# Expert rows of a mixture-of-experts stage that carry their own scale, shift and probabilities, fetches that add into the residual, and parts of 8, 48 and 8 tiles

**Trace summary.** The page is one execution under the profiler, slowest core; times in us unless marked ns, Lnnn a source line. Parts: engine busy times, 40 slices in busy tenths (PEclk is TensorE's granted clock), DMA queues, the critical chain, the costliest instruction groups (busy, mean ns, idle before and its releaser), DMA issues. The chain is left out here.

```text
span 3630.2 us, 52929 instructions
## 1 busy us (share of the span) xinstructions
PE 3038.1 (84%) x17100; PEld 2123.8 (59%) x17101; DVE 1845.7 (51%) x3332; ACT 1003.7 (28%) x2234; POOL 966.0 (27%) x1048
## 2 busy tenths in 40 slices
PE   5998998999899378888887678776539999999994
PEld 2777677678578355555554334574516666666662
DVE  5355446436436699999996546335622222222222
ACT  1233234224234222222221223463202222222221
POOL 1001000000100244444442223224167254000885
PEclk9998998999899699999998779656869999999997
DMA  3000000000000240000000000002423222111333
GB/s 109 2 2 1 1 2 1 1 2 1 1 2 1 68 177 0 0 0 0 0 0 14 24 23 35 12 0 85 149 91 127 74 81 80 43 46 47 104 104 106
DMA packets 89578, 146.71 MB, mean 40 GB/s; under 512 B 12824, under 2 KB 67736, under 8 KB 89240
## 3 DMA queue, kind: packets, MB, share of 16 engines
q1 hardware_dynamic: 75400, 104.66, 8.6%
q0 software_dynamic: 14016, 39.86, 3.3%
HBM read 71.08 MB, written 73.40 MB: 40 GB/s over the span
## 5 line engine op out<-in xcount | busy, mean ns | idle before, releaser
L2085 PE MATMUL moe_ps<-moe_w,moe_xT 128*128 x1216 | 548.5, 594 | 1.7 <-ACT moe_xT L2113 1.7
L2133 DVE TENSOR_TENSOR moe_y<-moe_sg,moe_ps 128x512 f32<-128x512 f32 x152 | 104.6, 688 | 703.8 <-PE moe_ps L2085 668.5
L2085 PEld LDWEIGHTS moe_ps<-moe_w,moe_xT 128*128 128x128 f32 x1216 | 231.8, 191 | 228.9 <-issue 221.3
L1021 PE MATMUL ffn_ps_gu<-ffn_w_gu_T,ffn_xqT 128*128 128x352 f32 x1024 | 324.5, 471 | 2.9 <-DVE ffn_h L989 2.5
L2102 PE MATMUL moe_ps<-moe_w,moe_yT 128*128 x1216 | 287.6, 380 | 0.0
L323 POOL TENSOR_TENSOR x<-x,att_bo 128x256 f32 x64 | 46.2, 757 | 862.6 <-DVE att_xn L342 862.6
L1021 PEld LDWEIGHTS ffn_ps_gu<-ffn_w_gu_T,ffn_xqT 128*128 128x128 f32 x1024 | 192.0, 192 | 122.2 <-issue 25.4
L1977 POOL DMA_INDIRECT moe_ya<-rows_out,moe_pos x128 | 125.1, 977 | 467.9 <-issue 341.2
L2102 PEld LDWEIGHTS moe_ps<-moe_w,moe_yT 128*128 128x128 f32 x1216 | 219.5, 191 | 23.4
L1040 PE MATMUL ffn_ps_y<-ffn_w_d_T,ffn_hqT 128*128 128x256 f32 (+1 forms) x768 | 210.0, 420 | 5.4 <-ACT ffn_hqT L946 3.8
L964 POOL TENSOR_TENSOR ffn_ah<-ffn_ah,ffn_mh 128x704 f32<-128x704 f32 x64 | 107.1, 1674 | 397.0 <-DVE ffn_ah L781 397.0
(11 more groups left out here) (339 smaller groups left out, 5873.4 us busy)
## 6 DMA issues: line engine op xcount, KB each, us to landing
rows_in<-ffn_zeros SPq DMA_DIRECT2D x38, 512.0 KB, 5.2
moe_xi<-rows_in SPq DMA_DIRECT2D x152, 128.0 KB, 2.1
rows_out<-moe_yo SPq DMA_DIRECT2D x152, 128.0 KB
x<-in_hidden SPq DMA_DIRECT2D x8, 1024.0 KB, 11.9
gate_scratch<-ssm_gate SPq DMA_DIRECT2D x16, 512.0 KB, 2.6
ssm_gin<-gate_scratch SPq DMA_DIRECT2D x16, 512.0 KB, 4.1
moe_w<-in_w1T SPq DMA_DIRECT2D x2, 4096.0 KB, 20.1
out<-x POOLq DMA_DIRECT2D x12, 512.0 KB, 3.7
```

The source lines that it names most:

```text
L1021: ins = pe.matmul(ps_gu[:, n, 0:FF_HALF], xqT[:, slot, k * P:(k + 1) * P], w_gu_T[:, k, n * FF_HALF:(n + 1) * FF_HALF], start=(k == 0), st ...
L2085: ins = pe.matmul(ps[:, 1 + 2 * slot + half, :], xT4[:, slot, k * P:(k + 1) * P], w1[:, k, bass.ds(expert * (2 * INTER) + half * INTER, IN ...
L2133: dve.tensor_tensor(y[:, slot, :], sg[:, slot, :], ps[:, 2 + 2 * slot, :], ALU.mult).then_inc(s["y"], 1)
```

**Old kernel.**

| what | value |
|---|---|
| median of 3 runs | 3622.68 us (3622.62 to 3627.85) |
| profiled execution, its own time | 3631.97 us |
| its span in the trace | 3630.2 us |
| TensorE busy | 3038.1 us, 84% of the span |
| VectorE busy | 1845.7 us, 51% |
| ScalarE busy | 1003.7 us, 28% |
| GpSimd busy | 966.0 us, 27% |
| TensorE in 2650 to 2700 us | 7.52 us busy |
| TensorE in 2800 to 3500 us | 700.00 us busy, granted clock 1.00 |
| GpSimd in 2800 to 3500 us | 244.35 us busy |
| TensorE in 3600.00 to 3630.20 us | 0.00 us busy |
| median time to landing of a scatter, a fetch, an output of the end | 2.4, 2.8, 3.4 us |

**Computes.**

```python
def _L1_ffn_ref(hidden_states, w1, w2, router_w):
    x = hidden_states.reshape(-1, orig_shape[-1])            # 8192 tokens x 256
    probs = jax.nn.softmax(x @ router_w.T, axis=-1)          # 8 experts
    topk_w, sel = jax.lax.top_k(probs, 2)
    combine = (jax.nn.one_hot(sel, 8) * topk_w[..., None]).sum(axis=1)
    h = jnp.einsum('td,eid->tei', x, w1)                     # w1: 8 x 1024 x 256
    y = h[..., 512:] * jax.nn.silu(h[..., :512])
    return jnp.einsum('tei,ehi,te->th', y, w2, combine)      # w2: 8 x 256 x 512

x = x + _L1_ffn_ref(_layernorm(x), w1, w2, router_w)
```

**Patch.** The rows scattered are now the rows of x as they stand, 266 numbers wide: 256 of x, then the scale and shift of the layernorm and the eight probabilities, which VectorE copies beside x after the softmax. VectorE normalises each slot when it has been loaded (`arrive`). ScalarE reads the slot's expert, copies that expert's probability to `wrow`, and multiplies by it when it takes the slot's result out of PSUM. The fetches are indirect DMAs that add into x; the second fetch of a group of four tiles is issued when the group's first has landed, and the group's output after the second. The parts are 8, 48 and 8 tiles, with one slot fewer each (23, 103 and 23). The last part is collected by GpSimd in the same block as the others.

```diff
@@ -23,6 +23,9 @@
 FF_ROW_TILES = FF // FF_ROWS
 KF = -(-FF // P)
 
+EXPERTS = 8
+ROW_SCALE, ROW_SHIFT, ROW_PROBS = D, D + 1, D + 2
+ROW = D + 2 + EXPERTS
 ZERO_ROWS = 4
 
 
...
@@ -116,7 +119,8 @@
         def sb(name, shape, dt=F32):
             return ctx.enter_context(nc.sbuf_tensor(name, shape, dt))
 
-        self.x = sb("x", [P, TILES, D])
+        self.rows = sb("x", [P, TILES, ROW])
+        self.x = self.rows[:, :, 0:D]
         self.stats = sb("stats", [P, TILES, 6])
         self.rstd = sb("rstd", [P, TILES])
         self.shift = sb("shift", [P, TILES])
...
@@ -914,8 +918,9 @@
                 n = 0
                 for rows in to_clear:
                     for first in range(0, rows.shape[0], P * ZERO_ROWS):
-                        sp.dma_start(rows[first:first + P * ZERO_ROWS, :].rearrange("(p r) d -> p (r d)", p=P),
-                                     zeros[:]).then_inc(s["cleared"], 16)
+                        each = min(ZERO_ROWS, (rows.shape[0] - first) // P)
+                        sp.dma_start(rows[first:first + P * each, :].rearrange("(p r) d -> p (r d)", p=P),
+                                     zeros[:, 0:each * ROW]).then_inc(s["cleared"], 16)
                         n += 1
                 sp.wait_ge(s["cleared"], 16 * n)
 
...
@@ -1705,15 +1710,15 @@
                         ins.then_inc(s["dd"], 1)
 
 
-EXPERTS, INTER = 8, 512
+INTER = 512
 KI = INTER // P
 
 
-PART_TILES = (TILES // 4, TILES // 2, TILES // 4)
+PART_TILES = (TILES // 8, TILES - TILES // 4, TILES // 8)
 PARTS = len(PART_TILES)
 PART_FIRST = tuple(sum(PART_TILES[:part]) for part in range(PARTS))
 
-PART_SLOTS = tuple(2 * tiles + EXPERTS for tiles in PART_TILES)
+PART_SLOTS = tuple(2 * tiles + EXPERTS - 1 for tiles in PART_TILES)
 SLOT_FIRST = tuple(sum(PART_SLOTS[:part]) for part in range(PARTS))
 MOST_SLOTS = max(PART_SLOTS)
 SLOTS = sum(PART_SLOTS)
...
@@ -1882,6 +1887,9 @@
                     c.link(dve.tensor_reduce(mx[:], lg[:], X_AXIS, ALU.add))
                     c.link(dve.reciprocal(mx[:], mx[:]))
                     c.link(dve.tensor_tensor(lg[:], lg[:], of_token(mx), ALU.mult))
+                    dve.tensor_copy(sh.rows[:, :, ROW_PROBS:ROW], lg[:])
+                    dve.tensor_copy(sh.rows[:, :, ROW_SCALE:ROW_SCALE + 1], sh.rstd[:, :, None])
+                    c.link(dve.tensor_copy(sh.rows[:, :, ROW_SHIFT:ROW_SHIFT + 1], sh.shift[:, :, None]))
 
                     for n, one in ((0, one1), (1, one2)):
                         c.link(dve.tensor_reduce(weight[:, n, :], lg[:], X_AXIS, ALU.max))
...
@@ -1926,11 +1934,12 @@
                                                  small[:, 1, :, None, :].broadcast_to(square), ALU.mult))
                         c.link(dve.tensor_reduce(into, cross[:], X_AXIS, ALU.add))
 
-                    slots = (1, PARTS, MOST_SLOTS, E8)
-                    c.link(dve.tensor_tensor(cmp[:], slot_no[:, None, :, None].broadcast_to(slots),
-                                             small[0:1, 3, :, None, :].broadcast_to(slots), ALU.is_ge))
-                    c.link(dve.tensor_reduce(tef[:], cmp[:], X_AXIS, ALU.add))
                     for part in range(PARTS):
+                        of = (1, PART_SLOTS[part], E8)
+                        upto = slice(0, PART_SLOTS[part])
+                        c.link(dve.tensor_tensor(cmp[:, upto, :], slot_no[:, upto, None].broadcast_to(of),
+                                                 small[0:1, 3, part, None, :].broadcast_to(of), ALU.is_ge))
+                        c.link(dve.tensor_reduce(tef[:, part, upto], cmp[:, upto, :], X_AXIS, ALU.add))
                         c.link(dve.tensor_scalar(te[:, SLOT_FIRST[part]:SLOT_FIRST[part] + PART_SLOTS[part]],
                                                  tef[:, part, 0:PART_SLOTS[part]], E8 - 1.0, None, ALU.min))
 
...
@@ -1948,58 +1957,47 @@
                         c.link(dve.tensor_reduce(idx[:], ca[:], X_AXIS, ALU.add))
                         c.link(dve.tensor_copy(pos[:, n, :], idx[:]))
 
-        SC = 4
-        xr = ctx.enter_context(nc.sbuf_tensor("moe_xr", [P, SC, D], F32))
-        ya = ctx.enter_context(nc.sbuf_tensor("moe_ya", [P, SC, 2, D], F32))
-        scattered = [s["sc0"], s["sc1"], s["sc2"], s["sc3"]]
-        fetched = [s["g0"], s["g1"], s["g2"], s["g3"]]
-
-        def normalise_rows(eng, i):
-
-            if i >= SC:
-                eng.wait_ge(scattered[i % SC], 32 * (i // SC))
-            eng.tensor_scalar(xr[:, i % SC, :], sh.x[:, i, :], sh.rstd[:, i:i + 1],
-                              sh.shift[:, i:i + 1], ALU.mult, ALU.add).then_inc(s["rn"], 1)
-
-        def scatter_rows(pool, i):
-
-            pool.wait_ge(s["rn"], i + 1)
-            for n in range(2):
-                pool.indirect_dma_start(
-                    out=rows_in[part_of(i)], out_offset=bass.IndirectOffsetOnAxis(ap=pos[:, n, i:i + 1], axis=0),
-                    in_=xr[:, i % SC, :], in_offset=None).then_inc(scattered[i % SC], 16)
-
-        def fetch_rows(pool, i):
-
-            if i >= SC:
-                pool.wait_ge(s["fin"], 2 * (i - SC + 1))
-            for n in range(2):
-                pool.indirect_dma_start(
-                    out=ya[:, i % SC, n, :], out_offset=None, in_=rows_out[part_of(i)],
-                    in_offset=bass.IndirectOffsetOnAxis(ap=pos[:, n, i:i + 1], axis=0)).then_inc(fetched[i % SC], 16)
+        def scatter_part(pool, part):
+
+            for i in tiles_of(part):
+                for n in range(2):
+                    pool.indirect_dma_start(
+                        out=rows_in[part], out_offset=bass.IndirectOffsetOnAxis(ap=pos[:, n, i:i + 1], axis=0),
+                        in_=sh.rows[:, i, :], in_offset=None).then_inc(s["scattered"], 16)
+            pool.wait_ge(s["scattered"], 32 * (PART_FIRST[part] + PART_TILES[part]))
 
         out_tiles = out.rearrange("b (i p) d -> p (b i) d", p=P)
         OG = 4
-
-        def send_out(eng, i, sent):
-
-            if i % OG == 0:
-                eng.wait_ge(s["fin"], 2 * i)
-                eng.dma_start(out_tiles[:, i - OG:i, :], sh.x[:, i - OG:i, :]).then_inc(sent, 16)
+        first = [s["first0"], s["first1"]]
+        second = [s["second0"], s["second1"]]
+
+        def add_rows(pool, group, n, landed):
+
+            for i in range(OG * group, OG * (group + 1)):
+                pool.indirect_dma_start(
+                    out=sh.x[:, i, :], out_offset=None, in_=rows_out[part_of(i)],
+                    in_offset=bass.IndirectOffsetOnAxis(ap=pos[:, n, i:i + 1], axis=0),
+                    compute_op=ALU.add).then_inc(landed[group % 2], 16)
+
+        def collect_part(pool, part):
+
+            groups = [i // OG for i in tiles_of(part)[::OG]]
+            for group in range(groups[0], groups[-1] + 3):
+                if group in groups:
+                    add_rows(pool, group, 0, first)
+                if group - 1 in groups:
+                    pool.wait_ge(first[(group - 1) % 2], 16 * OG * ((group - 1) // 2 + 1))
+                    add_rows(pool, group - 1, 1, second)
+                if group - 2 in groups:
+                    of = slice(OG * (group - 2), OG * (group - 1))
+                    pool.wait_ge(second[group % 2], 16 * OG * ((group - 2) // 2 + 1))
+                    pool.dma_start(out_tiles[:, of, :], sh.x[:, of, :]).then_inc(s["sent"], 16)
 
 
         with nc.Block() as block:
-            @block.vector
-            def _(dve):
-                for i in tiles_of(0):
-                    normalise_rows(dve, i)
-
             @block.gpsimd
             def _(pool):
-                for i in tiles_of(0):
-                    scatter_rows(pool, i)
-                for q in scattered:
-                    pool.wait_ge(q, 32 * PART_TILES[0] // SC)
+                scatter_part(pool, 0)
 
 
 
...
@@ -2017,23 +2015,12 @@
             load_sems = [s["in0"], s["in1"], s["in2"], s["in3"]]
             store_sems = [s["st0"], s["st1"]]
 
-            def pool_add(pool, i):
-
-                pool.wait_ge(fetched[i % SC], 32 * (i // SC + 1))
-                for n in range(2):
-                    if i or n:
-                        pool.wait_ge(s["fin"], 2 * i + n)
-                    pool.tensor_scalar(yw[:, n, :], ya[:, i % SC, n, :], weight[:, n, i:i + 1], None,
-                                       ALU.mult).then_inc(s["yw"], 1)
-                    pool.wait_ge(s["yw"], 2 * i + n + 1)
-                    pool.tensor_tensor(sh.x[:, i, :], sh.x[:, i, :], yw[:, n, :], ALU.add).then_inc(s["fin"], 1)
-
             with nc.Block() as block:
                 @block.sync
                 def _(sp):
                     def load(n, slot, u, part, place):
                         sp.wait_ge(s["placed"], part + 1)
-                        at_least(sp, s["tx4"], n - 3)
+                        at_least(sp, s["xt4"], n - 3)
                         sp.dma_start(xi[:, u, :], rows_in[part][bass.ds(place * P, P), :]).then_inc(load_sems[u], 16)
 
```

(83 more changed lines are left out.)

**Predicted.** TensorE was taken to bound the slot loop, GpSimd's indirect DMAs the head and tail. Savings of 17, 20 and 17 us (54 us), less some 12 us of late collection, gave 42 us less: 3581 us, range 3560 to 3612.

**Effect.** Slower: a run takes 0.7% more time than it did.

The changed kernel takes 3646.91 us (median of 5 runs, 3644.29 to 3657.31), the kernel before 3622.68 us: a ratio of 1.007, interval 1.0052 to 1.0088, that is 24 us or 0.7% more. The prediction was 3581 us.

A forecast was written before the change was run, and what follows sets the result against it.

The forecast's parts named there:

- the collection's size: Middle part's collection on GpSimd: 96 fetches, 12 output issues and landings take 140 us against about 128 us, some 12 us late.
- a window of 128 us: Beside the middle part's collection: the last part's slots and its shorter drain leave GpSimd about 128 us.
- a tail of 30 us: Behind the last slot: sixteen fetches, one landing, one store and the end take 30 us, not 47 us, so 17 us less.
- The milder way down: GpSimd's collection: adding fetches cost 0.3 us more each, over 96 + 16 fetches giving back 34 us, 3614 us.
- the head: Before the slot loop: first part of 8 tiles, not 16, so 16 scatters fewer at 1.26 us, 20 us less.
- the slots: Slot loop, bound by TensorE: slots fall from 152 to 149, 3 x 5.82 = 17 us less.
- the middle part's scatters: GpSimd inside the loop: 96 scatters need about 124 us beside a first part of 134 us, which just fits.
- ScalarE's added work: Each slot, ahead of the transposed copy: expert read and small copy take 0.5 to 0.9 us, with 0.95 us free.
- The strongest way to slower: In each of 149 slots: read and copy take about 1.5 us, TensorE waits 0.55 us, 82 us in all, 3662 us.

**Why the prediction was wrong: a fetch that adds takes 1.84 us of GpSimd, not 1.25 us.**

**The main cause.** Each of the 128 indirect fetches now adds into x during the transfer, and GpSimd issues one every 1.84 us where a copying fetch came every 1.25 us. With the adding taken out and everything else left as changed, the kernel took 3583.8 us in place of 3646.9 us, and the fetches came every 1.25 us again. So the adding costs 63 us, the rest of the change saves 41 us against the 3625.3 us of the kernel before (14 runs beside the experiments), and 22 us of loss are left against that median. The extra 0.59 us works twice: 96 fetches for the middle part ran past the last part's 23 slots, and the 16 fetches behind the last slot took longer. The Trainium skill, "DMA: Bandwidth & Descriptors", section "SWDGE vs HWDGE vs iDMA", says that adding during a DMA is left to GpSimd's software path, where a program on GpSimd computes the descriptors. The traces agree as far as they show it: the indirect transfers, copying or adding, are in the software queue, whose packets rose from 14,592 without the adding to 26,880 with it, at the same 42.62 MB.

**The step that failed: the collection's size.** The prediction priced a fetch that adds like one that copies, and took 140 us for the middle part's collection against a window of 128 us, so that GpSimd would be 12 us late; the same price gave a tail of 30 us. The window was right: 125 us from the collection's start to the last slot's store. The collection took 189.7 us, the last part's followed 64.8 us late and took 40.2 us. So the stretch behind the last slot grew from 46.8 us to 105.0 us, where the prediction had 12 + 30 = 42 us. That is 63 us of the miss of 66 us; the loop, 3 us less shortened than foretold, is the rest. That the kernel with copying fetches came within 3 us of the 3581 us foretold is in part luck: its middle collection took 131.6 us where 140 us had been reckoned, and this made up for the loop and for a tail of 31.8 us in place of 30 us.

**The milder way down that was named was too mild.** It allowed 0.3 us more for each fetch, or 3614 us; the trace has 0.59 us. At twice the allowance, 112 x 0.6 = 67 us on top of 3581 us make 3648 us, 1 us above what was measured. The way it would come about was right; its price had no row behind it, and the chance given to a slower kernel was 0.05.

**Right: the head.** Sixteen scatters fewer ahead of the loop were to save 20 us; from the first scatter to the first hidden product (the first product with an expert's weights) the trace went from 48.5 to 28.6 us.

**Right in direction: the slots.** Three slots fewer were to save 17 us, and the loop became 13.7 us shorter. The steady spacing stayed 5.82 us; from the first to the fourth hidden product it took 19.9 us in place of 16.8 us, which is 3 us of the difference.

**Right: the middle part's scatters fit beside the first part's slots.** They were to take 124 us beside 134 us of slots, and TensorE was busy for the whole of 2700 to 2900 us, across the change of parts. In the kernel before, given the same parts, TensorE did wait there for 13.9 us: there GpSimd also normalises each tile, and needs 3.16 us for a tile with its two scatters, against 2 x 1.27 us here.

**Right in the steady loop, missed at its start: ScalarE's added work.** The expert read and small copy were taken as 0.5 to 0.9 us in 0.95 us of room ahead of the next load of weights, and they measured 0.8 us. The strongest way to slower that was named, a wait of TensorE in every slot, did not happen. But the margin was thin: the gap between the end of ScalarE's transposed copy and that load fell from 0.94 to 0.14 us (medians), and 0.13 us is what it measures in the first slots, where TensorE does wait for the copy. Ahead of the first three hidden products TensorE waited 1.53, 1.27 and 1.51 us for the copy, against 0.56, 0.55 and 0.55 us before: 2.7 us in all that the prediction, which read its room from a slot of the steady state, did not have.

**What the parts and the fetches did between them.** With the new fetches and the parts of before (16, 32 and 16 tiles) the kernel took 3638.5 us: the middle collection fitted, but 32 adding fetches stood behind the last slot, and the collection there took 71.7 us in place of 46.8 us. With 8, 40 and 16 tiles it took 3622.0 us (ratio to before 0.9988, interval 0.9974 to 1.0002): GpSimd then waited 60 us for the last slot, and the short head paid for the long tail. The kernel before with 8, 48 and 8 tiles took 3787.3 us, because its way to collect a tile, two fetches and four GpSimd operations, takes 6.06 us and so holds GpSimd back still longer. Against that, the adding fetch is a relief inside the loop (two fetches and a share of an output, 3.9 us a tile) and a burden behind it, where VectorE had done the sums beside GpSimd's fetches at 2.5 us a tile.

**Left open.** Whether the 0.59 us go into writing more descriptors or into waiting for the queue was not separated; contention with the slots' traffic is ruled out, since fetches after the last slot, with no other engine busy, also come every 1.84 us. The blocks ahead of the last one ended at 2557.5 and 2559.0 us in the two traces of the old code and between 2546.8 and 2557.0 us in the four of the new; this moves a single profiled time by as much as the smaller differences here. Part of it goes with TensorE's granted clock: from 2100 to 2125 us it was 0.86 in three traces (both of the old code, and the new one with 8, 40 and 16 tiles) and 1.00 in the other three, and from the last layernorm statistics of the third block to the first of the fourth (tile `stats`) the former took 541.6 to 544.1 us and the latter 536.4 to 536.6 us. What the clock follows there is not shown.

**What to carry to other kernels.**

When part of the work moves to an engine that runs beside the bottleneck, compare what it has to do in each window with how long the window is, here 96 fetches against 23 slots; what overruns is added to the end in full. An indirect DMA that adds spares the buffer and the sums, but its price on the issuing engine has to be measured before it is counted with the price of a copy. Behind the last slot, where other engines are idle, copying and letting one of them add can be the faster way: for 16 tiles it took 46.8 us here, and the adding fetches 71.7 us. And a margin that is read from a slot of the steady state need not hold in the first slots of a loop: here TensorE waited there for what it no longer waited for later.

**What the runs showed of the hardware.**

- An indirect DMA of 128 rows of 1 KB took GpSimd 0.95 us as a copy and 1.53 us as an add into SBUF, each with 0.30 us to the next; to landing it was 2.8 and 3.8 us (medians), and the software queue held 96 packets more for each.
- Scatters of rows of 1064 bytes came every 1.27 us, those of 1024 bytes every 1.26 us.
- A register read on ScalarE that chooses a column, with the copy of that 128 x 1 column (0.19 us), moved the next instruction back by 0.8 us (0.84 us after the transposes in place of 0.04 us).
- GpSimd's alternation of fetches and arithmetic on one tile took 6.06 us where its busy times add up to 5.3 us; the 0.76 us between is idle time between its instructions, which a sum of busy times leaves out.
